# The second half's norm on GpSimd and its keys and values in plain fp32, ahead of a self attention on eight cores

## The chip, the cores and the metric

One Trainium2 chip, all 8 cores, one program on each. The time is that of the whole execution on the device in microseconds, which is that of its slowest core. TensorE (PE), VectorE (DVE), ScalarE (ACT), GpSimd (POOL) and SyncE (SP) run their own instruction streams and meet on semaphores.

## The reference

Two transformer blocks on x, shape (2, 1024, 256), fp32, 16 heads of 16:

```python
# block 0 (cross attention and MLP)
x = x + attention(layernorm(x, ln1) @ Wq, layernorm(ctx) @ Wkv) @ Wproj + bproj
x = x + gelu(layernorm(x, ln3) @ W1 + b1) @ W2 + b2
# block 1: self attention, cross attention, MLP
h = layernorm(x, ln1_g, ln1_b)
q, k, v = h @ sa_wq.T + sa_bq, h @ sa_wk.T + sa_bk, h @ sa_wv.T + sa_bv
x = x + softmax(q @ k.T / 4) @ v @ sa_wo.T + sa_bo        # per head, 1024 keys
x = x + cross_attention(layernorm(x, ln2)) ...
x = x + mlp(layernorm(x, ln3)) ...
```

## The kernel before

Each core owns 256 of the 2048 tokens (four cores share one sequence). As the self attention wants the keys and values of the whole sequence, each core computes block 0 for all 1024 tokens of its sequence, in two halves of 512 (c = 0, 1), its own tokens standing first, and from the self attention on only its own 256.

Products that must be exact are split: an fp32 operand is written as a high and a low part of type fp32r (WH and WL for weights, XTH and XTL for activations), and three products (high with high, high with low, low with high) take the place of one (`split_mm`, lines 405 to 407 of the profile). Other products are plain fp32 on fp32 tiles (XF, WF). The records of the trace show a plain fp32 product as two.

A half's way to keys, queries and values is a "front", here A1[0] and A1[1]: VectorE takes the statistics of X (lines 951, 954), GpSimd the reciprocal deviation `rstd` (1181, 1184), VectorE the norm into XA, four tiles of 128 x 256 (961), TensorE eight transposes (397), ScalarE the affine into XF, two of 128 x 512 (791), and the high part XTH (798), VectorE the low part XTL (970). Six ITEMS are key or query blocks; 4 and 5 are the two key blocks of half 1. Each is one product into a PSUM bank, then cut into three bf16 parts: `part1` on ScalarE (834), a residual on VectorE (994), `part2` on ScalarE (840), `part3` on GpSimd (1190). SP stores the parts to DRAM and loads them back, stacked, as STK (keys) and QS (queries). Values are `pe_values`, two pairs of token tiles for each half, evacuated by ScalarE (848) and given their bias by GpSimd (1203, `pool_values`).

The self attention runs in steps s from -8 to 34 on each engine in its own hand-written order. A "row" r is a group of four heads in one half of the keys. Step s makes two query-key products of full scores (line 676) for the row maxima, of which VectorE takes 16 (eight pairs of 128 x 1024, line 1130) ahead of step 0 and later ones one by one (1138); from step 0 on it also makes the transposed scores (691), ScalarE's exponentials (919) and, a step later, the values products (717). The maxima of a row are cut into bf16 parts on GpSimd (1177, 1224, in `pool_msplit`, four instructions), transposed by TensorE (726, row 0 in step -4), copied by ScalarE (929) and sent by a DMA on SP's queue (1295) into the rows of QS that the transposed scores read. Step 0 begins when the seventh pair of maxima is done, and its first full product needs the eighth.

In steps -7 to -2 TensorE has three products of no use after its own work (`pe_warm(3)`, line 381). In step -5 it transposes A1[1], whose norm VectorE does in step -6; VectorE's two XTL stand in step -4; in steps -4 and -3 stand items 4 and 5, after the step's products and row 0's transposes; in steps 1 and 3 the two pairs of values of half 1. GpSimd, in order: rstd of A1[1]; a wait for its norm; the parts of row 0's maxima (step -5); the values' bias of half 0 (step -4, after a wait for XTL of A1[1]); part3 of items 4 and 5; the parts of row 1 (step 0). ScalarE does part1 of both items and then part2 of both in step -3.

Weights come in 16 blocks of 512 columns. GpSimd rounds blocks 0 to 13 less the first into WH and WL (lines 1177, 1210) and copies the last ones into WF (1177), between the biases of block 0 and its MLP; blocks 10 and 12 are the self attention's key and value weights.

Of the kernel before, what the change touches and what calls it, by code (L numbers as in the profile page):

```python
# [73 lines left out]
def build(nc, x_d, ctx_d, w_d, wm_d, wc_d, cols_d, rows_d, out_d):  # L74
    es = ExitStack()
    with es:
# [11 lines left out]
        WL = sb("WL", [P, NSB, 512], F32R)  # L88
        WF = sb("WF", [P, NWB - NSB, 512], F32)
        XTH = sb("XTH", [P, 2, CT, CH], F32R)  # L90
# [164 lines left out]
        M0.append(front(TPC, TPC, 0, 0, "l0_ln3_w", "l0_ln3_b", mi=1))  # L255
        A1 = [front(0, TPC, 1, 0, "l1_ln1_w", "l1_ln1_b", mi=0), front(TPC, TPC, 0, 2, "l1_ln1_w", "l1_ln1_b", mi=1)]
        P1 = plain(0, OT, 0, xa=0)
# [16 lines left out]
        split = stage(w_high=NSB - 1, w_low=NSB - 1)  # L274
        full = stage(w_full=NWB - NSB)
        split1 = stage(w_high=MLPB, w_low=MLPB)
# [133 lines left out]
        def pe_item(pe, k):  # L410
# [7 lines left out]
                     ).then_inc(it["mm"].sem, 1)  # L418

        def tok_mm(f, blk, t, out):  # L420

            return split_mm(out, [(XTH[:, f.slot, ct, t * P:(t + 1) * P], XTL[:, f.slot, ct, t * P:(t + 1) * P],
                                   wsq(WH, blk, ct, 0, D), wsq(WL, blk, ct, 0, D)) for ct in range(CT)])
# [36 lines left out]
        def pe_values(pe, c, i, bank):  # L460
            f = A1[c]
            pe.wait_ge(*f["xl"].at(CT))
            pe.wait_ge(*split["w_low"].at(WB_SV))
            for t in (2 * i, 2 * i + 1):
                last = tok_mm(f, WB_SV, t, PS[:, bank, (t % 2) * D:(t % 2 + 1) * D])
            last.then_inc(vj[c]["vm"].sem, 1)
# [212 lines left out]
        def pe_self_step(pe, s):  # L679
# [27 lines left out]
            if 0 <= s - 1 < KPC * NR:  # L707
                rv, kv = divmod(s - 1, KPC)
                cv, qv = divmod(rv, NQ)
                pe.wait_ge(*C1["exped"].at(2 * s))  # L710
                if kv == 0:
                    pe.wait_ge(*C1["os"].at(rv))
                    if qv == 0:

                        join(pe, vj[cv], "vev")
                for i in range(QUAD):
                    last = nc.tensor.matmul(PS[VW * i:VW * i + VW, 6, 0:OWN],  # L717
                                            VWT[:, KPC * cv + kv, QUAD * qv + i, :],
                                            PT[:, (2 * (s - 1) + i // 2) % EXPS, (i % 2) * OWN:(i % 2 + 1) * OWN],
                                            start=(kv == 0), stop=(kv == KPC - 1))  # L720
                last.then_inc(C1["pv"].sem, 1)
            for r2 in range(NR):
                if s == turn_rows(r2):
# [455 lines left out]
        def pool_rstd(pool, f):  # L1179
# [5 lines left out]
                                    ).then_inc(f["rs"].sem, 1)  # L1185

        def pool_part3(pool, k):
            n = ITEMS[k][4]
# [111 lines left out]
        def _(sp):  # L1300
# [51 lines left out]
            rows1(0)  # L1352
            sp_store(sp, (4, 5))
            rows1(1)
# [15 lines left out]
        def _(pe):  # L1370
# [60 lines left out]
            for s in STEPS1:  # L1431
# [3 lines left out]
                pe_self_step(pe, s)  # L1435
                if -LEAD < s < -1:
                    pe_warm(3)
# [5 lines left out]
                if s == A1_TR + 1:  # L1443
                    join(pe, vj[0], "vcopied")
                    pe_norm_transposes(pe, A1[1])
                if s in A1_MM:
                    join(pe, A1[1], "xl")
                    pe_item(pe, 4 + A1_MM.index(s))
                if s in A1_V:
# [54 lines left out]
        def _(act):  # L1504
# [66 lines left out]
            for s in STEPS1:  # L1571
# [4 lines left out]
                act_self_step(act, s)  # L1576
                if s == A1_MM[1]:
                    for k in (4, 5):
                        act_part1(act, k)
                    for k in (4, 5):  # L1580
                        act_part2(act, k)
                if s == P1_HALF:

                    join(act, A1[1], "xl")
                    act_plain(act, P1, 0, OWN)
# [23 lines left out]
        def _(dve):  # L1609
# [78 lines left out]
            for s in STEPS1:  # L1688
                if s == A1_TR + 2:
                    dve_xl(dve, A1[1])  # L1690
                dve_self_step(dve, s)
                if s == A1_TR:
                    dve_norm(dve, A1[1], [(A1[0]["tr"], CT)])
                if s - 1 in A1_MM:
                    dve_res(dve, 4 + A1_MM.index(s - 1))
# [24 lines left out]
        def _(pool):  # L1720
# [23 lines left out]
            def weights(k):  # L1744
# [5 lines left out]
                if k >= NSB:  # L1750
                    pool_copy(WF[:, k - NSB, :], RAW[:, slot, :]).then_inc(full["w_full"].sem, 1)
                    return
                pool_weights(pool, split, -1, k, RAW[:, slot, :], k)
            pool.wait_ge(*cx[0]["c_ks"].at(CT))
            pool.wait_ge(s_hmask, 1)
# [34 lines left out]
            join(pool, split, "w_low")  # L1790
            join(pool, full, "w_full")
            nc.gpsimd.memset(VWT[:, :, :, HD:VW], 0.0).then_inc(s_vw, 1)
            pool.wait_ge(s_vw, 1)
            nc.gpsimd.memset(VWT[:, :, :, HD:OW], 1.0).then_inc(s_vw, 1)
            pool_rstd(pool, A1[1])
            join(pool, A1[1], "xn")
            def weights_mlp1(k):
# [3 lines left out]
            for s in STEPS1:  # L1801
                pool_self_step(pool, s)
                if s == turn_rows(0):
                    join(pool, A1[1], "xl")
                    for i in range(2):
                        pool_values(pool, 0, i)
                if s == A1_MM[1]:
                    pool_part3(pool, 4)
                    pool_part3(pool, 5)
                if s in A1_V:  # L1810
# [34 lines left out]

A1_TR, A1_MM, A1_V = -6, (-4, -3), (1, 3)

# [53 lines left out]
```

## Time and profile before

| | |
|---|---|
| median of 3 runs | 261.24 us (261.11 to 262.73) |
| profiled execution | 263.9 us |
| its spans, fastest and slowest core | 255.6 and 261.4 us |
| busy share, slowest core | PE 91%, DVE 55%, ACT 50%, POOL 38% |
| mean granted clock, slowest and fastest core | 0.966 and 0.991 |

The profile is of the slowest core, core 3. Its times count from the first instruction of the span. A row of the timeline is start, duration, engine, line, operation, output and inputs, count, and in brackets how long the engine was idle before it and what ended that. The chain of waits is the chain of work that ended last, one piece a row: start, duration, engine, what.

### The profile page before, as it was taken

The page shows a single profiled execution, that of the slowest core. Times are in us where ns is not written, and L with a number is a line of the kernel's source. Part 1 is how long each engine was busy: PE and PEld are TensorE (multiplying, and loading weights), DVE is VectorE, ACT ScalarE, POOL GpSimd, SP SyncE. Part 2 cuts the span into 40 slices and gives each one's busy share as a digit, 9 for nine tenths or more (in the row PEclk, how much of TensorE's full clock was granted, in tenths as well). Part 3 has the DMA queues.
Part 4 walks back from the last instruction along what each step waited for, and adds up shares of the span by engine and source line. Part 5 has one row for each costly group of instructions (what it writes and reads, how often), then busy time and mean ns, then how long its engine had stood idle before and what let it go on. Part 6 is the DMA issues. An engine that isn't in the chain of part 4 may idle for free.

```text
span 261.4 us, 4467 instructions; the slowest of 8 cores (255.6 to 261.4 us)
## 1 busy us (share of the span) xinstructions
PE 236.7 (91%) x1642; PEld 152.1 (58%) x1642; DVE 145.0 (55%) x281; ACT 131.5 (50%) x242; POOL 98.4 (38%) x158
## 2 busy tenths in 40 slices
PE   7599899897998999999999779999998889899994
PEld 5365332434566999978995336544443344676594
DVE  4555233344725856484629774667798335674531
ACT  0333455365537347447751443677886741264461
POOL 8142742608181059822001342454177603500300
PEclk9858999999979999999999997999999999999999
DMA  5990202040000000000395933450440000000001
GB/s 111 279 333 34 63 18 83 11 150 4 0 0 10 7 0 3 0 0 3 90 231 162 228 89 89 123 140 2 164 161 5 1 3 0 1 3 0 3 0 40
DMA packets 7175, 17.28 MB, mean 66 GB/s; under 512 B 1078, under 2 KB 4739, under 8 KB 6323
## 3 DMA queue, kind: packets, MB, share of 16 engines
q1 hardware_dynamic: 7155, 17.01, 23.4%
q8 instruction: 13, 0.21, 0.3%
q14 instruction: 7, 0.06, 0.1%
HBM read 14.63 MB, written 2.23 MB: 64 GB/s over the span
## 4 chain that ended last, share of the span: by engine, by line
PE 69%; DVE 14%; issue 6%; ACT 4%; DMA 3%; POOL 2%; DVEq 0%; SPq 0%; ACTq 0%; POOLq 0%
PE PS L405 6%; PE PS L406 5%; PE PS L407 5%; PE PS L717 5%; PE PS L691 4%; PE PS L397 4%; PE PS L676 4%; PE PS L561 4%; PE PS L547 4%; PE PS L590 3%; DVE nmax L1130 3%; PE PS L603 3%; PE PS L505 3%; PE PS L501 3%; PE PS L502 3%
## 5 line engine op out<-in xcount | busy, mean ns | idle before, releaser
L919 ACT ACTIVATE PTG<-PS 128x512 f32<-128x512 f32 x64 | 34.7, 596 | 4.2 <-PE PS L691 3.8
L1130 DVE TENSOR_REDUCE nmax<-PS 128x2 f32<-128x1024 f32 x24 | 29.0, 1220 | 6.2 <-PE PS L676 6.1
L1181 POOL TENSOR_SCALAR var_eps<-mv 128x4 f32<-128x4 f32 (+1 forms) x8 | 2.3, 283 | 78.4 <-DVE mv L954 33.9
L1035 DVE TENSOR_TENSOR GHL<-PTG,GHL 128x512 fp32r<-128x512 f32 (+1 forms) x23 | 16.4, 713 | 22.0 <-ACT GHL L862 22.0
L676 PE MATMUL PS<-STK,QS 112*128 112x512 bf16 x64 | 23.1, 384 | 1.9 <-DVE nmax L1130 1.8
L691 PE MATMUL PS<-QS,STK 115*128 115x256 bf16 x128 | 23.5, 275 | 1.2 <-DVE nmax L1130 1.2
L405 PE MATMUL PS<-XTH,WH 128*128 128x512 f32 (+1 forms) x58 | 21.5, 371 | 2.0 <-DVE XTL L970 2.0
L717 PE MATMUL PS<-PTG,VWT 128*32 128x256 f32 x256 | 20.9, 398 | 1.2 <-ACT OS L869 0.8
L1057 DVE TENSOR_REDUCE hmax<-PS 128x8 f32<-128x616 f32 x16 | 12.5, 797 | 16.6 <-PE PS L561 16.5
L885 ACT ACTIVATE PARTS<-PS 77x1024 f32<-77x1024 f32 x16 | 15.4, 1015 | 12.1 <-issue 10.6
L855 ACT ACTIVATE PTG<-PS,colv 128x512 f32<-128x512 f32 (+1 forms) x24 | 14.8, 618 | 12.8 <-PE PS L407 11.5
L406 PE MATMUL PS<-XTH,WL 128*128 128x512 f32 (+1 forms) x58 | 20.9, 360 | 0.0
L407 PE MATMUL PS<-XTL,WH 128*128 128x512 f32 (+1 forms) x58 | 20.7, 358 | 0.0
L501 PE MATMUL PS<-WH,GHL 128*128 128x256 f32 x78 | 19.8, 284 | 0.0
L502 PE MATMUL PS<-WL,GHL 128*128 128x256 f32 x78 | 19.7, 283 | 0.0
L1197 POOL TENSOR_TENSOR X<-X,rowv 128x256 f32<-128x256 f32 x22 | 17.2, 809 | 5.8 <-DVE XA L961 5.8
L862 ACT CAST GHL<-PTG 128x512 fp32r<-128x512 f32 (+1 forms) x23 | 12.8, 556 | 11.0 <-PE PS L505 10.4
L691 PEld LDWEIGHTS PS<-QS,STK 115*128 115x128 bf16 x128 | 10.6, 98 | 12.3 <-ACT PTG L919 3.5
L1210 POOL TENSOR_TENSOR WL<-VWT,WH 128x512 fp32r<-128x512 f32 x12 | 15.7, 1306 | 1.0
L502 PEld LDWEIGHTS PS<-WL,GHL 128*128 128x128 f32 x78 | 14.8, 189 | 0.6
L501 PEld LDWEIGHTS PS<-WH,GHL 128*128 128x128 f32 x78 | 14.7, 189 | 0.6
L1138 DVE TENSOR_REDUCE nmax<-PS 128x1 f32<-128x512 f32 x16 | 10.3, 686 | 7.2 <-PE PS L676 7.1
(175 smaller groups left out, 507.7 us busy)
## 6 DMA issues: line engine op xcount, KB each, us to landing
STK<-k_parts SPq DMA_DIRECT2D x8, 384.0 KB, 5.0
PARTS<-weights_mlp SPq DMA_DIRECT2D x2, 1024.0 KB, 5.0
VWT<-weights SPq DMA_DIRECT2D x1, 1792.0 KB, 14.3
VWT<-weights SPq DMA_DIRECT2D x3, 512.0 KB, 3.5
k_parts<-PARTS SPq DMA_DIRECT2D x12, 128.0 KB
QS<-q_parts SPq DMA_DIRECT2D x4, 384.0 KB, 6.7
X<-x SPq DMA_DIRECT2D x2, 512.0 KB, 8.9
rowv<-rows SPq DMA_DIRECT2D x1, 896.0 KB, 15.2
```

The lines of the kernel that those rows point to most:

```text
L405: nc.tensor.matmul(out, lh, rh, start=(k == 0), stop=False)
L406: nc.tensor.matmul(out, ll, rh, start=False, stop=False)
L407: last = nc.tensor.matmul(out, lh, rl, start=False, stop=(k == n - 1))
L501: nc.tensor.matmul(PS[:, 4 + t, 0:D], gh, w2(WH, h), start=(h == 0), stop=False)
L502: nc.tensor.matmul(PS[:, 4 + t, 0:D], gh, w2(WL, h), start=False, stop=False)
L676: nc.tensor.matmul(PS[:, smax_bank(m), :], QS[0:SK, c, QUAD * q + i, t * P:(t + 1) * P], STK[0:SK, c, QUAD * q + i, :], start=True, stop=T ...
L691: last = nc.tensor.matmul(PS[:, st_bank(s, e), (i % 2) * OWN:(i % 2 + 1) * OWN], STK[0:SKM, c, QUAD * q + i, kt * P:(kt + 1) * P], QS[0:SK ...
L717: last = nc.tensor.matmul(PS[VW * i:VW * i + VW, 6, 0:OWN], VWT[:, KPC * cv + kv, QUAD * qv + i, :], PT[:, (2 * (s - 1) + i // 2) % EXPS, ...
L919: nc.scalar.activation(PT[:, k % EXPS, :], PS[:, st_bank(s, e), :], ACT.Exp, scale=SCALE).then_inc(C1["exped"].sem, 1)
L1035: nc.vector.tensor_tensor(GL[:, i % GEL, 0:n], GF[:, i % 2, 0:n], GH[:, i % GEL, 0:n].bitcast(F32), ALU.subtract).then_inc(F["gl"].sem, 1)
L1130: nc.vector.tensor_reduce(nmax1[:, c, q, j:j + 2], PS[:, smax_bank(m):smax_bank(m) + 2, :], AX.X, ALU.max, negate=True).then_inc(C1["maxed ...
L1197: nc.gpsimd.tensor_tensor(X[:, t, :], X[:, t, :], nc_row, ALU.add).then_inc(tally.sem, 1)
```

## The change

- A1[1] is no longer split: no XTH and XTL of it. Its norm moves from VectorE (step -6) to GpSimd, right behind rstd (`pool_norm`).
- Items 4 and 5 and half 1's values are plain fp32 products on XF and on two plain copies of weight blocks 10 and 12, which GpSimd makes behind the split of each (WF grows by two blocks).
- Item 4 stands inside step -4, ahead of row 0's transposes; item 5 in step -2. `part1`, the residual, `part2` and `part3` of the two are taken one after the other.
- The values' bias of half 0 moves on GpSimd ahead of the parts of row 0's maxima.
- The fillers stand in steps -7 and -6 only.
- SP issues the three stores of item 4, then those of item 5.

```diff
-        A1 = [front(0, TPC, 1, 0, "l1_ln1_w", "l1_ln1_b", mi=0), front(TPC, TPC, 0, 2, "l1_ln1_w", "l1_ln1_b", mi=1)]
+        A1 = [front(0, TPC, 1, 0, "l1_ln1_w", "l1_ln1_b", mi=0),
+              front(TPC, TPC, 0, 2, "l1_ln1_w", "l1_ln1_b", mi=1, split=False)]
+        def pe_item_plain(pe, k):
+            f, _, m, _, n, bank, _ = ITEMS[k]
+            pe.wait_ge(*full["w_plain"].at(1))
+            for ct in range(CT):
+                pe.wait_ge(*f["xf"].at(ct + 1))
+                last = nc.tensor.matmul(PS[:, bank, 0:n], WF[:, NWB - NSB, ct * D + m * P:ct * D + (m + 1) * P],
+                                        XF[:, ct, 0:n], start=(ct == 0), stop=(ct == CT - 1))
+            last.then_inc(it["mm"].sem, 1)
 # pe_values, c == 1
+                    for ct in range(CT):
+                        last = nc.tensor.matmul(out, XF[:, ct, t * P:(t + 1) * P],
+                                                WF[:, NWB - NSB + 1, ct * D:(ct + 1) * D], start=(ct == 0),
+                                                stop=(ct == CT - 1))
 # pe_self_step, behind the step's products
+            if s == A1_MM[0]:
+                pe_item_plain(pe, 4)
+        def pool_norm(pool, f, last):
+            pool.wait_ge(*f["rs"].at(1))
+            pool.wait_ge(*last["tr"].at(CT))
+            for t in range(f.n):
+                nc.gpsimd.tensor_scalar(XA[:, f.xa, t, :], X[:, f.t0 + t, :], mv[:, f.mi, t, 0:1],
+                                        rstd[:, f.mi, t:t + 1], ALU.subtract, ALU.mult).then_inc(f["xn"].sem, 1)
 # SP
-            sp_store(sp, (4, 5))
+            sp_store(sp, (4,))
+            sp_store(sp, (5,))
 # TensorE
-                if -LEAD < s < -1:
+                if -LEAD < s < A1_TR + 1:
                     pe_warm(3)
-                if s in A1_MM:
-                    join(pe, A1[1], "xl")
-                    pe_item(pe, 4 + A1_MM.index(s))
+                if s == A1_MM[1]:
+                    pe_item_plain(pe, 5)
 # ScalarE
-                if s == A1_MM[1]:
-                    for k in (4, 5):
-                        act_part1(act, k)
-                    for k in (4, 5):
-                        act_part2(act, k)
+                if s in A1_MM:
+                    act_part1(act, 4 + A1_MM.index(s))
+                if s - 1 in A1_MM:
+                    act_part2(act, 4 + A1_MM.index(s - 1))
 # VectorE
-                if s == A1_TR + 2:
-                    dve_xl(dve, A1[1])
-                if s == A1_TR:
-                    dve_norm(dve, A1[1], [(A1[0]["tr"], CT)])
 # GpSimd
+                if k in (WB_SK, WB_SV):
+                    pool_copy(WF[:, NWB - NSB + (k == WB_SV), :], RAW[:, slot, :]).then_inc(full["w_plain"].sem, 1)
-            join(pool, A1[1], "xn")
+            pool_norm(pool, A1[1], A1[0])
+            for i in range(2):
+                pool_values(pool, 0, i)
-                if s == turn_rows(0):
-                    join(pool, A1[1], "xl")
-                    for i in range(2):
-                        pool_values(pool, 0, i)
-                if s == A1_MM[1]:
-                    pool_part3(pool, 4)
-                    pool_part3(pool, 5)
+                if s in A1_MM:
+                    pool_part3(pool, 4 + A1_MM.index(s))
-A1_TR, A1_MM, A1_V = -6, (-4, -3), (1, 3)
+A1_TR, A1_MM, A1_V = -6, (-4, -2), (1, 3)
```

## Rows read from the trace of the kernel before

**Rows 1.** The page: the span, and those of the cores.

```profile
span 261.4 us, 4467 instructions; the slowest of 8 cores (255.6 to 261.4 us)
```

**Rows 2.** Busy time by stretch: us, PE, PEld, DVE, ACT, POOL, clock, DMA share, GB/s.

```profile
175.00:190.00 15.00, 15.00 (x141) 6.81 (x141) 11.53 (x12) 12.16 (x27) 5.57 (x15) 1.00 0.31 96
```

**Rows 3.** The chain of waits, core 3, 138 to 160 us.

```profile
143.89 0.41 DVE XA L961
...
144.44 1.22 PE PS L397 x4
...
145.77 1.45 ACT XF L791 x2
...
149.85 0.23 PE PS L407
...
154.95 0.74 DVE PARTS L994
155.69 1.14 DVE nmax L1130
```

**Rows 4.** VectorE's timeline, core 3, from its first paired maxima.

```profile
140.49 3.48 DVE L1130 TENSOR_REDUCE nmax<-PS 128x2 f32<-128x1024 f32 x3 [0.25 <-PE PS L676]
...
148.96 1.22 DVE L1130 TENSOR_REDUCE nmax<-PS 128x2 f32<-128x1024 f32 x1
151.32 1.23 DVE L1130 TENSOR_REDUCE nmax<-PS 128x2 f32<-128x1024 f32 x1 [1.14 <-PE PS L676]
```

**Rows 5.** GpSimd's timeline, core 3, 140 to 152 us.

```profile
140.61 1.02 POOL L1184 TENSOR_TENSOR rstd<-var_eps,half 128x4 f32<-128x4 f32 x1
146.58 0.20 POOL L1177 TENSOR_SCALAR nparts<-nmax 128x8 bf16<-128x8 f32 x1 [4.96 <-DVE nmax L1130]
...
147.44 0.20 POOL L1224 TENSOR_TENSOR nparts<-nres,nparts 128x8 bf16<-128x8 f32 x1
149.12 2.52 POOL L1203 TENSOR_TENSOR VWT<-VWT,rowv 128x512 f32<-128x512 f32 x2 [1.48 <-DVE XTL L970]
```

**Rows 6.** TensorE's timeline, core 3, step -5 and steps 1 and 2.

```profile
143.34 0.81 PE L381 MATMUL PS<-KSC,identb 128*128 128x512 bf16 x3
...
159.27 1.08 PE L717 MATMUL PS<-PTG,VWT 128*32 128x256 f32 x8
...
160.36 0.58 PE L405 MATMUL PS<-WH,XTH 128*128 128x256 f32 x1
...
162.47 0.28 PE L407 MATMUL PS<-WL,XTH 128*128 128x256 f32 x1
```

**Rows 7.** Busy time by stretch, columns as in rows 2; the last is core 0's.

```profile
146.00:149.00 3.00, 1.50 (x7) 0.32 (x5) 1.65 (x4) 2.39 (x5) 0.81 (x4) 1.00 1.00 235
155.00:157.00 2.00, 0.42 (x3) 0.17 (x4) 1.82 (x3) 1.12 (x2) 1.29 (x2) 1.00 0.41 119
158.00:162.00 4.00, 3.87 (x22) 2.38 (x22) 1.96 (x4) 1.54 (x4) 0.43 (x3) 0.57 0.28 91
...
152.00:155.00 3.00, 3.00 (x17) 1.01 (x14) 2.49 (x4) 1.79 (x3) 0.79 (x5) 0.50 0.42 131
```

**Rows 8.** The chain of waits, fp32 products; below it, a GpSimd copy by form.

```profile
36.08 1.92 PE PS L547 x4
...
238.51 0.87 PE PS L435 x4
...
L1177 POOL TENSOR_SCALAR WH<-VWT 128x512 fp32r<-128x512 f32 x12 | 7.9, 654 | 1.4 <-DVE XA L961 1.2
```

**Rows 9.** Timelines of GpSimd and of VectorE around the first layer's MLP.

```profile
77.82 1.27 POOL L1210 TENSOR_TENSOR WL<-VWT,WH 128x512 fp32r<-128x512 f32 x1
...
114.29 0.55 POOL L1181 TENSOR_SCALAR var_eps<-mv 128x4 f32<-128x4 f32 x1 [4.33 <-DVE mv L954]
...
78.50 1.74 DVE L970 TENSOR_TENSOR XTL<-XF,XTH 128x512 fp32r<-128x512 f32 x2 [0.64 <-ACT XTH L812]
...
119.85 1.29 DVE L970 TENSOR_TENSOR XTL<-XF,XTH 128x512 fp32r<-128x512 f32 x2 [1.90 <-ACT XTH L798]
```

More of the change, by code:

```diff
@@ L88, in build @@
         WL = sb("WL", [P, NSB, 512], F32R)
-        WF = sb("WF", [P, NWB - NSB, 512], F32)
+        WF = sb("WF", [P, NWB - NSB + 2, 512], F32)
         XTH = sb("XTH", [P, 2, CT, CH], F32R)
@@ L274, in build @@
         split = stage(w_high=NSB - 1, w_low=NSB - 1)
-        full = stage(w_full=NWB - NSB)
+        full = stage(w_full=NWB - NSB, w_plain=2)
         split1 = stage(w_high=MLPB, w_low=MLPB)
@@ L461, in pe_values @@
             f = A1[c]
-            pe.wait_ge(*f["xl"].at(CT))
-            pe.wait_ge(*split["w_low"].at(WB_SV))
-            for t in (2 * i, 2 * i + 1):
-                last = tok_mm(f, WB_SV, t, PS[:, bank, (t % 2) * D:(t % 2 + 1) * D])
+            if c == 0:
+                pe.wait_ge(*f["xl"].at(CT))
+                pe.wait_ge(*split["w_low"].at(WB_SV))
+            else:
+                pe.wait_ge(*f["xf"].at(CT))
+                pe.wait_ge(*full["w_plain"].at(2))
+            for t in (2 * i, 2 * i + 1):
+                out = PS[:, bank, (t % 2) * D:(t % 2 + 1) * D]
+                if c == 0:
+                    last = tok_mm(f, WB_SV, t, out)
+                else:
+                    for ct in range(CT):
+                        last = nc.tensor.matmul(out, XF[:, ct, t * P:(t + 1) * P],
+                                                WF[:, NWB - NSB + 1, ct * D:(ct + 1) * D], start=(ct == 0),
+                                                stop=(ct == CT - 1))
             last.then_inc(vj[c]["vm"].sem, 1)
@@ L1576, in _ @@
                 act_self_step(act, s)
-                if s == A1_MM[1]:
-                    for k in (4, 5):
-                        act_part1(act, k)
-                    for k in (4, 5):
-                        act_part2(act, k)
+                if s in A1_MM:
+                    act_part1(act, 4 + A1_MM.index(s))
+                if s - 1 in A1_MM:
+                    act_part2(act, 4 + A1_MM.index(s - 1))
                 if s == P1_HALF:
-                    join(act, A1[1], "xl")
+                    join(act, vj[1], "vm")
                     act_plain(act, P1, 0, OWN)
@@ L1790, in _ @@
             join(pool, split, "w_low")
-            join(pool, full, "w_full")
+            join(pool, full, "w_full w_plain")
             nc.gpsimd.memset(VWT[:, :, :, HD:VW], 0.0).then_inc(s_vw, 1)
```

## The prediction

> **What bounds the kernel now.** I read the spans first: the profiled execution took 263.9 us, its slowest core spans 261.4 us, its fastest 255.6 [rows 1]; so 2.5 us lie around the span. The median of the runs is 261.24 us. I make the sum in the profiled execution and take its difference off the median, as the change touches none of what lies around the span.
>
> TensorE is busy 91% of the span, and in the body of the self attention it is never idle: 15.00 of 15.00 us from 175 to 190 [rows 2]. So what the lead (steps -8 to 0) gains or loses goes to the end one to one, as every later step hangs on TensorE. Next the chain of waits between 140 and 160 us: it leaves TensorE and goes norm on VectorE at 143.89, transposes 144.44, the affine on ScalarE 145.77, then, at 154.95, the residual of the second key block, and the eighth paired maximum at 155.69, whose end at 156.83 lets the next query-key product go [rows 3]. The reader is to see that two chains cross: the keys of half two, and eight paired maxima on VectorE.
>
> VectorE's own timeline shows how they cross: three maxima take 3.48 us from 140.49, so 1.16 each when fed back to back, but the norm stands ahead of the fourth, both XTL ahead of the fifth (148.96), and the sixth starts only at 151.32 [rows 4]. Eight maxima and two residuals of 0.74 [rows 3] would need 8 x 1.16 + 1.48 = 10.8 us: 151.3 instead of 156.8. Some 5.5 us is the most that VectorE's order can give back.
>
> **The change, part by part.** *Norm on GpSimd.* rstd ends at 140.61 + 1.02 = 141.63 [rows 5]. The trace has no norm there. Lower bound: a one-input copy of 512 columns took 0.65 on average [rows 8], some 0.6 undisturbed, and short ones 0.20 [rows 5], so 256 columns some 0.4 at 0.20 + half of 0.4. Upper bound: the two-input bias add, 2.52 us for two of 512 columns [rows 5], which is 0.63 for 256 if it scales, and as no operand per partition has been seen on GpSimd I allow 1.0. I take 0.4, the row of the same operation: four end at 143.2. Upper end: 145.6.
> TensorE has the products of step -5 behind it at 143.34, where three fillers stand [rows 6]; now it starts the transposes there. Eight take 1.0: 144.4. ScalarE's two affines (1.45) [rows 3] end at 145.5, against 147.22. The two XTH copies and both XTL go.
>
> *First key product ahead of row 0's transposes, in plain fp32.* Two fp32 products of 512 columns took 1.92 us in four records at the full clock [rows 8], and take double at the half; the six split products follow each other at 0.23 [rows 3], 1.4 with 0.2 for the first to come through. So +0.3 an item. After the step's two products (to 144.85) item 4 runs 144.85 to 146.8. It stands ahead of the transposes for which GpSimd must have the maxima in parts. Before, these ran 146.58 to 147.64 [rows 5]. Now GpSimd has norm, then the two value bias adds (2.52), then the parts (1.07): 143.2 + 2.5 + 1.1 = 146.8, the fourth maximum being there by 145.1. TensorE hardly waits, but the bias adds now stand ahead of the parts, so each us that the norm is longer comes through in full from here. Row 0's DMA is issued behind its transposes and so some 0.8 us sooner; the second half's key and query loads queued before it still fill the DMA engines (share 1.00 from 146 to 149 [rows 7]), and step 0 needs it only at 151.3: hidden, with little to spare.
>
> *What VectorE does then.* Maxima 3 and 4 end at 145.1 and 146.3; 5 waits for TensorE, which comes past the transposes at 147.0: its products end 147.45. So maximum 5 (counted from 0) ends at 148.7, first residual 149.4, maxima 6 and 7 150.6 and 151.85, against 156.83. Item 5, now in step -2, runs 147.9 to 149.8, in cover of these. The second residual now stands behind maximum 7: 152.6, then ScalarE's second part 153.3, and only then the first exponential. That is the new latest wait. Exponentials 153.3 to 154.4, then the first values product at 154.9, where before it ran at 159.27 [rows 6]: **-4.4 us**.
>
> *Values of half two in plain fp32.* Two pairs. Each was 12 split products; the first stood from 160.36 to 162.6 [rows 6], 2.25 us, most of it at the half clock. Now 4 fp32 products of 256 columns; two took 0.87 [rows 8], so 1.74 at full clock, 3.4 at half. The second pair (1.54 before, estimated from the first's fast half) costs +0.2. The first: -0.5 to +1.2; I take **+0.6**, sum **+0.8**.
>
> *The clock.* TensorE's grant was 0.57 on average from 158 to 162 us, most of it the lower level (1.2 GHz), after TensorE had been idle for most of 155 to 157; that cost some 4 x 0.43 = 1.7 us. The fastest core shows one such stretch at the same work, 0.50 from 152 to 155 of its own time [rows 7]. Now 12 fillers (0.81 for three with the last one's way through [rows 6], some 3 us in all) go between steps -5 and -2; TensorE does other things then, but from 150.3 to 153.9 it has only about 0.9 us of work. I expect the stretch to come again, with the first values, and to cost the same: **0**. Bounds: -1.7 if it doesn't come, +2.9 (below) if it comes ahead of item 5.
> A rule of the Trainium skill, in "TensorE: Matmul & The Clock Gate", section "HAM oscillation", says that idle stretches between bursts send the clock back to half and each burst then starts cold. The trace agrees with its direction [rows 7]; the sum takes it as no change, and by the rule alone, with the fillers gone, it would be the third rival.
>
> *Two plain weight copies on GpSimd.* The one behind block 10 falls at 79.1, in TensorE's wait for XTL of the first MLP half. There the two XTL took 1.74 beside GpSimd's 1.27 us subtraction, and 1.29 where GpSimd was idle [rows 9]. The copy makes the second XTL share too: 0 to +0.6; **+0.5**. It is on the path, since TensorE is busy from there on. The Trainium skill, "SBUF — State Buffer", on the shared port pair: VectorE with two SBUF inputs and GpSimd lock each other out for a whole instruction. By that the second XTL would wait for a whole copy, 0.6; the sum would be 0.1 more. The copy behind block 12 and its stretch, about 1 us, fits in GpSimd's 4.33 us idle before 114.29 [rows 9]: 0; without that cover +1.
>
> *The rest.* Stores of item 4 now go before those of item 5, SP's queue being free after row 0: the keys of half two are needed only at step 8, some 12 us after the stores. SP waits longer for item 5's last part (about 154.5) with row 1's DMA behind it; row 1's parts follow it on GpSimd anyway, near 155.8, before TensorE asks at 155.9. 0; if it comes late, 1:1.
>
> Sum: -4.4 + 0.8 + 0 + 0.5 = -3.1 us. 263.9 becomes 260.8, and 261.24 becomes **258.1 us**.
>
> **The rivals.** *GpSimd is the new chain* (259.9): its norm takes about 0.8 an instruction, not 0.4; the values' bias and the parts come 1.6 to 1.8 us later, TensorE waits in step -4, VectorE idles behind it. Gain 1.3. For it: the two-input add comes to 0.63 at this size undisturbed [rows 5], and here VectorE works beside it. Against it: the norm reads one tensor, and VectorE's maxima read PSUM. From 1.2 us an instruction nothing would be left.
> *The half clock goes away* (256.4): TensorE's emptiest stretch was 155 to 157; with an evener lead the grant stays 1.00. -3.1 - 1.7. Against it: 0.9 us of work in 3.6.
> *Slower or nothing: the half clock comes ahead of item 5* (261.0 to 262): the mechanism is the missing fillers between steps -5 and -2. At half, item 5 takes 3.4, not 1.9, and the two steps' products 0.9 more: maximum 7 ends 2.4 later, the values run all at half (+0.5 more): -3.1 + 2.9, and over 261.24 if a second low stretch follows (+1 or more): 262. It decides from a fall before 148 us. Against it: the grant stayed 1.00 through 146 to 149, where TensorE was idle for half of the time [rows 7].
> *It doesn't reach the end* (261.5): the lead is shorter but step 0 waits for row 0's DMA, or step 8 for the keys. For it: loads fill the DMA engines before it; against: the gap of 3 us and of 12.
>
> **How the numbers follow.** A difference under 1% (2.6 us) is about what a measurement of this kernel can't tell from no change. Forecast (257.0 to 259.2) 0.46; GpSimd's chain 0.22; no half clock 0.12; slower's mechanism 0.12 (half of it over 261.24, a third over 263.9); not reaching the end 0.08. Faster by over 1% is below 258.6: 0.55; within 1%: 0.40; slower: 0.05. The range goes from 255.9, the lost half clock with XTL untouched, to 261.6, the last rival; it leaves out some 0.1.
>
> **What would show it.** In the profile after: four GpSimd norms near 0.4; item 4 beginning some 4 us earlier relative to the first maximum; the eighth maximum some 11.4 us after the first's start (16.3 before); the first values product 14.4 us after it (18.8 before); one stretch at half clock; the first XTL pair of the MLP near 2.2. Wrong if GpSimd's norm passes 0.8, if TensorE waits for row 0's parts, or if a second half-clock stretch appears.

## The result: slower, and the profile after

The changed kernel takes 266.31 us (median of 4), beside 261.18 for the kernel before: ratio 1.0137, 95% interval 1.0089 to 1.0184. I had forecast 258.1, with a range from 255.9 to 261.6. The quotient of the two medians is 1.020; either way the changed kernel is slower. Ratios, here and below, are made from undisturbed executions alone (in some, the cores of one die run at a lower clock throughout), while a median takes in all.

The spans first (core, span, mean granted clock), changed kernel:

```profile
core 2: 263.7 us, clock 0.955
core 3: 256.4 us, clock 0.993
core 4: 256.7 us, clock 0.993
...
core 6: 263.8 us, clock 0.954
```

The fastest core spans 256.4 us, 0.8 more than before (255.6 in [rows 1]); the slowest spans 263.8, 2.4 more. The time is that of the slowest.

GpSimd's timeline of the slowest core, changed kernel, which answers to [rows 5]:

```profile
140.45 1.02 POOL L1207 TENSOR_TENSOR rstd<-var_eps,half 128x4 f32<-128x4 f32 x1
141.58 4.84 POOL L1214 TENSOR_SCALAR XA<-X,mv,rstd 128x256 f32<-128x256 f32 x4
146.38 2.51 POOL L1233 TENSOR_TENSOR VWT<-VWT,rowv 128x512 f32<-128x512 f32 x2
148.98 0.20 POOL L1200 TENSOR_SCALAR nparts<-nmax 128x8 bf16<-128x8 f32 x1
...
149.85 0.20 POOL L1254 TENSOR_TENSOR nparts<-nres,nparts 128x8 bf16<-128x8 f32 x1
```

Here is the first miss: the four norms take 4.84 us, one starting every 1.21 us. I had taken 0.4, and named a norm past 0.8 as a sign of being wrong. With the bias adds behind them the parts of row 0's maxima end at 150.05, 9.7 us after the first paired maximum began, where they ended 7.2 us after it before. TensorE's timeline of the same core shows who waits:

```profile
144.06 0.33 PE L398 MATMUL PS<-identf,XA 128*128 128x128 f32 x1 [0.61 <-POOL XA L1214]
145.27 0.33 PE L398 MATMUL PS<-identf,XA 128*128 128x128 f32 x1 [0.88 <-POOL XA L1214]
146.47 0.76 PE L398 MATMUL PS<-identf,XA 128*128 128x128 f32 x5 [0.88 <-POOL XA L1214]
147.07 0.60 PE L697 MATMUL PS<-STK,QS 112*128 112x512 bf16 x2
147.84 3.53 PE L426 MATMUL PS<-XF,WF 128*128 128x512 f32 x4 [0.17 <-ACT XF L814]
151.30 0.23 PE L749 MATMUL PS<-identb,nparts 128*24 128x128 bf16 x1
...
152.33 1.88 PE L426 MATMUL PS<-XF,WF 128*128 128x512 f32 x4
...
160.00 1.08 PE L738 MATMUL PS<-PTG,VWT 128*32 128x256 f32 x8
160.85 0.31 PE L749 MATMUL PS<-identb,nparts 128*24 128x128 bf16 x1
161.10 3.75 PE L484 MATMUL PS<-WF,XF 128*128 128x256 f32 x8
...
173.95 0.64 PE L738 MATMUL PS<-PTG,VWT 128*32 128x256 f32 x8
```

Three times the transposes wait for the next norm; then item 4 takes 3.53 us where item 5, products of the same size, takes 1.88; the first pair of values takes 3.75. The stretches of that core and of core 3 say why (us, PE, PEld, DVE, ACT, POOL, granted clock, DMA share, GB/s). Core 6:

```profile
143.00:147.00 4.00, 1.64 (x10) 0.92 (x9) 1.95 (x2) 0.08 (x1) 4.00 (x4) 1.00 1.00 214
147.00:151.00 4.00, 3.83 (x9) 1.33 (x6) 1.23 (x1) 1.36 (x2) 2.70 (x6) 0.58 1.03 247
158.00:165.00 7.00, 6.82 (x26) 4.01 (x27) 1.56 (x3) 2.18 (x6) 1.62 (x5) 0.52 0.38 106
```

Core 3:

```profile
139.50:143.50 4.00, 1.65 (x10) 0.93 (x9) 1.92 (x2) 0.11 (x1) 4.00 (x4) 1.00 1.02 225
143.50:147.50 4.00, 3.53 (x13) 1.32 (x12) 1.29 (x2) 2.01 (x4) 2.67 (x6) 1.00 1.04 243
154.50:161.50 7.00, 6.91 (x52) 4.15 (x52) 3.46 (x6) 3.38 (x7) 1.75 (x4) 1.00 0.64 170
```

Both cores' TensorE is starved alike (1.64 and 1.65 of 4 us, GpSimd busy for all 4), yet core 6's grant then falls near the 1.2 GHz level (0.58, and again 0.52 for seven us at the values) and core 3's stays at 1.00. This is the second miss: I had counted on one such stretch, and five of the eight cores have two.

VectorE, core 6, answers to [rows 4]: the maxima are in time up to the fourth; then VectorE starves behind TensorE, idle for 2.83 and 3.17 us:

```profile
140.33 4.62 DVE L1153 TENSOR_REDUCE nmax<-PS 128x2 f32<-128x1024 f32 x4 [0.25 <-PE PS L697]
147.78 1.23 DVE L1153 TENSOR_REDUCE nmax<-PS 128x2 f32<-128x1024 f32 x1 [2.83 <-PE PS L697]
152.17 1.23 DVE L1153 TENSOR_REDUCE nmax<-PS 128x2 f32<-128x1024 f32 x1 [3.17 <-PE PS L697]
```

**A measure of the lead.** Cores and executions differ by several us through the clock of the first 80 us, and that hides the lead: in the two profiles the cores were at half clock there for 0 to 13.7 us, and the first paired maximum starts between 134.9 and 140.6 us. So for each core I take two marks from its timelines: the start of the first paired maximum (140.33 here, 140.49 in [rows 4]) and the start of the sixth values product (173.95 here; 171.56 on core 3 before). Their distance is 31.07 us there and 33.62 here. What remains of the span behind the lead is nearly the same on all 16 cores of the two profiles, 89.2 to 90.1 us. The time at half clock is summed from stretches of 1 us over the lead.

| kernel | norm of half two | item 4 starts | first values product | lead, eight cores | us at half clock in the lead, cores |
|---|---|---|---|---|---|
| before | VectorE | +8.7 | +18.7 to 19.1 | 30.8 to 31.2 | 3.4 on all eight |
| changed | GpSimd, 4.84 us | +7.5 (+7.9 on one) | +17.7 to 19.8 | 29.6 to 33.7 | 0 on two, 3.4 on one, 6.8 on two, 10.2 on three |

Where the clock held (cores 3 and 4), the changed kernel's lead is 1.4 us shorter than core 3's before; where it was at half for 10.2 us it is 2.5 longer. The slowest cores of both kernels start the lead at the same time (140.3 and 140.6 us, 140.5 before), so the 2.4 us more of span lie in the lead.

### The profile page after: what moved, and what is told of

Read it like the earlier page. It is cut to its first block, busy times and chain, and to the rows that moved or that the text cites. A ratio compares the mean times of both kernels' runs of the same rounds, so it can differ in the third digit from the quotient of the medians.

```text
span 263.8 us, 4417 instructions; the slowest of 8 cores (256.4 to 263.8 us)
## 1 busy us (share of the span) xinstructions
PE 237.9 (90%) x1618; PEld 151.3 (57%) x1618; DVE 142.7 (54%) x275; ACT 130.5 (49%) x240; POOL 104.9 (40%) x164
## 4 chain that ended last, share of the span: by engine, by line
PE 65%; DVE 14%; issue 8%; POOL 5%; ACT 4%; DMA 2%; DVEq 0%; SPq 0%; ACTq 0%; POOLq 0%
PE PS L406 4%; PE PS L407 4%; PE PS L408 4%; PE PS L738 4%; PE PS L582 4%; PE PS L712 4%; PE PS L568 4%; PE PS L398 3%; PE PS L611 3%; PE PS L624 3%; PE PS L526 3%; PE PS L522 3%; PE PS L523 3%; PE PS L697 3%; DVE nmax L1153 3%
## 5 line engine op out<-in xcount | busy, mean ns | idle before, releaser
L1153 DVE TENSOR_REDUCE nmax<-PS 128x2 f32<-128x1024 f32 x24 | 28.9, 1220 | 10.4 <-PE PS L697 10.4
L1080 DVE TENSOR_REDUCE hmax<-PS 128x8 f32<-128x616 f32 x16 | 12.5, 798 | 16.6 <-PE PS L582 16.5
L406 PE MATMUL PS<-XTH,WH 128*128 128x512 f32 (+1 forms) x54 | 19.7, 365 | 1.9 <-DVE XTL L993 1.9
L878 ACT ACTIVATE PTG<-PS,colv 128x512 f32<-128x512 f32 (+1 forms) x24 | 14.8, 618 | 13.1 <-PE PS L408 12.6
L407 PE MATMUL PS<-XTH,WL 128*128 128x512 f32 (+1 forms) x54 | 19.3, 357 | 0.0
L408 PE MATMUL PS<-XTL,WH 128*128 128x512 f32 (+1 forms) x54 | 19.2, 356 | 0.0
L712 PEld LDWEIGHTS PS<-QS,STK 115*128 115x128 bf16 x128 | 10.9, 99 | 14.6 <-ACT PTG L942 4.8
L1240 POOL TENSOR_TENSOR WL<-VWT,WH 128x512 fp32r<-128x512 f32 x12 | 15.7, 1306 | 1.0
## 6 DMA issues: line engine op xcount, KB each, us to landing
VWT<-weights SPq DMA_DIRECT2D x1, 1792.0 KB, 14.8
```

The costliest lines, as they stand in the source:

```text
L406: nc.tensor.matmul(out, lh, rh, start=(k == 0), stop=False)
L407: nc.tensor.matmul(out, ll, rh, start=False, stop=False)
L408: last = nc.tensor.matmul(out, lh, rl, start=False, stop=(k == n - 1))
L712: last = nc.tensor.matmul(PS[:, st_bank(s, e), (i % 2) * OWN:(i % 2 + 1) * OWN], STK[0:SKM, c, QUAD * q + i, kt * P:(kt + 1) * P], QS[0:SK ...
L1153: nc.vector.tensor_reduce(nmax1[:, c, q, j:j + 2], PS[:, smax_bank(m):smax_bank(m) + 2, :], AX.X, ALU.max, negate=True).then_inc(C1["maxed ...
```

## The experiments

Each is the changed kernel with the edit shown, unless said otherwise. Ratios are to the kernel before on the same chip. Beside these runs its median was 262.35 us (norm on VectorE, the norm with subtract and multiply on constants, the two with fillers put back), 263.41 (the last two kernels) and 263.58 (the others), not 261.2 as above: the ratios compare, the times don't. Leads come from one profiled execution of each kernel.

**Norm on VectorE again.**

```diff
-            pool_norm(pool, A1[1], A1[0])
             for i in range(2):
                 pool_values(pool, 0, i)
+            join(pool, A1[1], "xn")
@@ VectorE, behind dve_self_step
+                if s == A1_TR:
+                    dve_norm(dve, A1[1], [(A1[0]["tr"], CT)])
```

> The changed kernel with the norm of half two back on VectorE in step -6, and the bias of half one's values on GpSimd ahead of its wait for that norm; all else as changed. Theory 1, the GpSimd norm (4 x 1.21 us in the changed kernel, where I had put 0.4) is what turned the gain into a loss: item 4 then starts 6.1 us after the first paired maximum (7.5 changed, 8.7 before), the first values product 16.0 after it (17.7 to 19.8 changed, 18.7 to 19.1 before), the sixth near 28.5 to 29.5 on all cores (29.6 to 33.7 changed, 30.8 to 31.2 before), the time 259.4. Rival, the fillers' loss and the clock do it: the first values product comes earlier, but a second stretch at half clock stands on most cores, the sixth values product comes at 31 or later and the time is 261.5 or more.

Ratio 0.998 (0.9933 to 1.0027), 261.61 us. Item 4 at +6.2, first values product at +16.0 on four cores: as theory 1 had it. Their lead is 28.0. But on the other four the grant was at half for 6.8 us and the lead is 30.6 to 30.9. Core 0, one of these, then core 4:

```profile
146.00:149.00 3.00, 1.34 (x7) 0.43 (x6) 3.00 (x5) 1.28 (x3) 1.15 (x1) 1.00 0.30 83
149.00:156.00 7.00, 6.33 (x23) 3.71 (x24) 2.04 (x4) 2.55 (x6) 1.92 (x5) 0.53 0.37 101
```

```profile
149.00:152.00 3.00, 1.04 (x6) 0.45 (x6) 3.00 (x5) 1.29 (x4) 1.15 (x1) 1.00 0.52 130
152.00:159.00 7.00, 6.39 (x47) 3.50 (x51) 3.64 (x6) 4.64 (x10) 3.20 (x6) 1.00 0.47 137
```

Core 0 had more work than core 4 in the 3 us ahead (1.34 beside 1.04) and fell all the same. So the theory and its rival each hold a part: the norm's place takes away the loss, and the clock eats the gain.

**The norm with constants.** It leaves the norm out of the computation: constants stand in place of the mean and the deviation.

```diff
-                nc.gpsimd.tensor_scalar(XA[:, f.xa, t, :], X[:, f.t0 + t, :], mv[:, f.mi, t, 0:1],
-                                        rstd[:, f.mi, t:t + 1], ALU.subtract, ALU.mult)
+                nc.gpsimd.tensor_scalar(XA[:, f.xa, t, :], X[:, f.t0 + t, :], 0.0, 1.0, ALU.subtract, ALU.mult)
```

> The changed kernel with the GpSimd norm on two constants, 0 and 1, in place of the mean and the deviation of each partition: the norm is left out of the computation. Theory 1a, the operand of each partition is what costs 1.21 us: an instruction takes 0.35 to 0.45, as the plain copy of this kind. Rival 1b, VectorE's maxima or anything beside it slow GpSimd down: it stays at 1.2. Under 1a item 4 starts 4.4 to 5 us after the first paired maximum and the first values product 14.4 to 15, with at most one stretch at half clock there.

Theory 1a falls: 1.07 us an instruction. The operands of each partition account for 0.15 of 1.22. Item 4 starts at +6.8. Four cores were never at half (lead 28.9), two were for 6.8 us (31.5) and two for 10.2 (33.1 and 33.2). The profiled execution took 263.22 us.

**Multiply and add with constants.** Again without the norm; the edit is shown against the last kernel.

```diff
-                                        0.0, 1.0, ALU.subtract, ALU.mult)
+                                        1.0, 0.0, ALU.mult, ALU.add)
```

> The changed kernel with the GpSimd norm as a multiply by 1 and an add of 0, the operations of its plain copies, in place of subtract and multiply with each partition's mean and deviation: the norm is left out of the computation. With subtract and multiply of constants an instruction took 1.05 us, with the operands of each partition 1.21. Theory 1c, the subtract is what is slow on GpSimd: 0.35 to 0.45 an instruction. Rival 1b, the place is what is slow (VectorE's maxima beside it, or fp32 tiles of X and XA): 1.0 to 1.1 again.

An instruction takes 0.41 us. The three forms so far in the groups by form (mean ns behind the busy us), each from its own kernel. Changed:

```profile
L1214 POOL TENSOR_SCALAR XA<-X,mv,rstd 128x256 f32<-128x256 f32 x4 | 4.8, 1220 | 0.1
```

Constants, subtract and multiply:

```profile
L1214 POOL TENSOR_SCALAR XA<-X 128x256 f32<-128x256 f32 x4 | 4.2, 1072 | 0.1
```

Constants, multiply and add:

```profile
L1214 POOL TENSOR_SCALAR XA<-X 128x256 f32<-128x256 f32 x4 | 1.5, 407 | 0.1
```

Same place, same tiles, same company, another pair of operations: a factor of 2.6. The place (1b) is out. It is also the run of my forecast's own condition, a norm of 0.4: item 4 at +4.5 (+4.4 forecast), the eighth maximum's end at +11.4 (as forecast), the first values product at +14.3 to 15.2 (+14.4 forecast), and one time of 258.11 beside 263.58. The lead is 26.3 to 26.5 on six cores that were never at half, and 27.4 and 28.2 on two that were for 3.4 us; the forecast, which kept one such stretch, makes it 31.07 - 4.4 + 0.8 = 27.5.

This run shows one wait more. Core 3, TensorE, the first transposed scores of step 0:

```profile
149.71 0.38 PE L712 MATMUL PS<-QS,STK 115*128 115x256 bf16 x2 [2.80 <-issue]
```

They start 12.54 us after the first paired maximum, though the seventh had ended at +10.27. ("issue" stands where the profile shows nothing that ended the idle time.) They also wait for row 0's DMA, whose last packet, by the semaphore updates of the trace, landed at +12.45. All eight cores waited for it: it landed at +11.4 to +12.6, and the scores started 0.09 us behind each time.

**The norm as multiply and add.**

```diff
+            nc.gpsimd.tensor_scalar(nmr[:, 0], mv[:, f.mi, :, 0], -1.0, 0.0, ALU.mult, ALU.add)
+            nc.gpsimd.tensor_tensor(nmr[:, 1], nmr[:, 0], rstd[:, f.mi, :], ALU.mult)
...
-                                        rstd[:, f.mi, t:t + 1], ALU.subtract, ALU.mult)
+                nc.gpsimd.tensor_scalar(XA[:, f.xa, t, :], X[:, f.t0 + t, :], rstd[:, f.mi, t:t + 1],
+                                        nmr[:, 1, t:t + 1], ALU.mult, ALU.add)
```

> The changed kernel with the same norm on GpSimd written as x times the deviation plus minus mean times deviation, the last from two small instructions more (some 0.6 us). Theory 1c: four instructions of 0.35 to 0.6 end 3.6 to 4.2 us after the first paired maximum (6.1 changed), item 4 starts at 5.5 to 6, the first values product at 15 to 15.7 and the sixth at 27.5 on cores without a half clock. Rival 1b: four of 1.2, item 4 at 8.1, the sixth values product at 30 to 34.

```profile
L1220 POOL TENSOR_SCALAR XA<-X,rstd,nmr 128x256 f32<-128x256 f32 x4 | 2.2, 554 | 0.1
```

Ratio 0.9908 (0.9864 to 0.9952), 260.61 us: item 4 at +5.5, first values product at +16.0 to 16.5 (15 to 15.7 expected), lead 28.4 to 30.3. Every core was at half for 3.4 or 6.8 us, all of it from +13.6 on; none fell at item 4.

**The fillers put back** in steps -5 to -2, norm still on GpSimd, and the same with the norm on VectorE.

```diff
-                if -LEAD < s < A1_TR + 1:
+                if -LEAD < s < -1:
                     pe_warm(3)
```

> The changed kernel with the fillers of steps -5 to -2 put back. Theory 2, it was the missing fillers that let the clock fall to half from some 143 us of the slowest cores' time: item 4 then runs in 1.9 us on all cores (3.5 on three of them now), the sixth values product comes 30 to 31 us after the first paired maximum on all, the time is 263. Rival, TensorE is starved by the GpSimd norm and the fillers, which all go in front of waits, change it little or only stand in the way: half-clock stretches on as many cores as now, each step's products 0.65 later, 266 to 268.

> Both: norm on VectorE and fillers in steps -7 to -2, all else as changed. If the clock needs the fillers: all cores at 1.00 until step 0, the sixth values product 29 to 30 us after the first paired maximum, 0.6 to 1.7 later than without fillers where no core falls, but earlier than there where one does; time 259 to 260. If it doesn't need them: the same stretches at half clock as without them, and 1 to 1.7 us later, 261.

With the norm on GpSimd: ratio 1.0064 (1.0022 to 1.0107), 264.3 us. The grant is at half for 3.4 us on seven cores and 6.8 on one, and the lead is 32.2 to 32.6 and 33.5 (30 to 31 expected): evener, and slower than the changed kernel where its clock held. The fall at item 4 still comes on seven cores, where I expected it on none, so the fillers didn't cure that; of the second stretches, five in the changed kernel, they left one. With the norm on VectorE: ratio 1.0001 (0.996 to 1.0041), 262.1 us, lead 29.6 on three cores without half clock and 30.8 to 30.9 on five with 3.4 us. The fillers cost 1.6 us of the lead where the clock holds (29.6 against 28.0) and save 3.4 us of half clock at most. They stand where TensorE isn't waiting. In the second run no core fell ahead of step 0 and the leads of 29.6 are as I expected, but there is no gain in the ratio (259 to 260 us expected).

**Fillers only where TensorE waits**, norm on VectorE.

```diff
-                if -LEAD < s < A1_TR + 1:
+                if -LEAD < s < A1_TR + 2 or s == -1:
                     pe_warm(3)
+                if s == 0:
+                    pe_warm(5)
```

> Norm on VectorE, and fillers only where TensorE waits anyway: three in each of steps -7 to -5, three in step -1, five after step 0's products. Without any of the last eleven the grant fell on four cores of eight for 6.8 us in the lead (sixth values product at 30.6 to 30.9 us after the first paired maximum against 28.0 on the cores where it stayed). If these stretches come from TensorE's idle time ahead of the first values: at most two cores fall, most have the sixth values product at 28.0 to 28.3, time 258.5. If the fillers' place or number doesn't matter: as many cores fall as before, 261.5.

Ratio 0.9886 (0.9816 to 0.9956), 260.76 us, four executions. The grant is 1.00 through the lead on all eight cores, and the lead is 28.0 on all. Item 4 at +6.2 and first values product at +16.0 (+16.25 on one) as without these fillers: they cost nothing. Core 3, the stretches that answer to those of the first experiment:

```profile
153.00:156.00 3.00, 2.17 (x12) 0.92 (x11) 3.00 (x5) 1.28 (x3) 1.23 (x2) 1.00 0.30 81
156.00:163.00 7.00, 6.91 (x54) 3.51 (x51) 3.65 (x7) 4.64 (x10) 2.98 (x6) 1.00 0.57 160
```

TensorE is busy for 2.17 of the 3 us ahead of the first values, not 1.0 to 1.3.

**The kernel before with the two weight copies alone.**

```diff
+                if k in (WB_SK, WB_SV):
+                    pool_copy(WF[:, NWB - NSB + (k == WB_SV), :], RAW[:, slot, :])
```

> The kernel before with the two plain weight copies on GpSimd and nothing else. My step: they lengthen the two XTL of the first MLP half where the cores started slowly, from 1.29 to 1.8 to some 2.1 to 2.7, and nothing where those ran earlier; the lead of the self attention as before, the sixth values product at 30.8 to 31.2. Rival: they also push something in the first MLP on GpSimd, and the MLP is longer on all cores.

The lead is that of before on seven cores (30.8 to 31.2; the eighth was at half for 6.8 us, 31.8), the XTL pair takes 1.6 to 2.1 us, and the one time is 261.76 beside 263.58. No loss to be seen. In the changed kernel itself, VectorE and then GpSimd of core 6:

```profile
78.01 2.06 DVE L993 TENSOR_TENSOR XTL<-XF,XTH 128x512 fp32r<-128x512 f32 x2 [0.64 <-ACT XTH L835]
```

```profile
78.47 1.06 POOL L1200 TENSOR_SCALAR WF<-VWT 128x512 f32<-128x512 f32 x1
```

The copy meets the second XTL as forecast (2.06 against 1.74 in [rows 9]), 0.3 us and not 0.5.

**Both repairs, and the residual moved.** The first is the multiply-and-add norm with the placed fillers. The second adds:

```diff
@@ VectorE
-                if s - 1 in A1_MM:
-                    dve_res(dve, 4 + A1_MM.index(s - 1))
+                if s == A1_MM[0] + 1:
+                    dve_res(dve, 4)
+                if s == 0:
+                    dve_res(dve, 5)
@@ ScalarE: part2 of item 5, GpSimd: its part3, both in step 1
@@ GpSimd: the values' bias of half 0 in step -4; SP
             sp_store(sp, (4,))
-            sp_store(sp, (5,))
             rows1(1)
+            sp_store(sp, (5,))
```

> Both repairs on the changed kernel: the GpSimd norm as multiply and add with each partition's operands, and the placed fillers (steps -7 to -5, -1, five after step 0). Each alone gave 0.991 and 0.989 of the time before. If the clock was all that held the multiply-and-add norm back (its cores had the sixth values product at 28.4 to 30.3 us after the first paired maximum, all with one or two stretches at half clock): 27.0 to 27.6 on all cores, time 0.984 to 0.987. Rival, the norm's and the fillers' gains are the same few us of waiting: 28 and 0.989.

> As the last, and the second residual and its second part moved behind the first two single maxima and the first exponentials (VectorE step 0, ScalarE and GpSimd step 1), the bias of half one's values on GpSimd back behind the parts of row 0's maxima, SP's row 1 DMA ahead of item 5's stores, two fillers after step 0. If the residual behind the eighth paired maximum is the latest wait ahead of the exponentials, as my forecast had it: the first values product 14.3 to 14.8 us after the first paired maximum (16 now), the sixth at 26 to 26.5, the time 0.98. Rival, the work only moves: row 1's parts, the values' bank or the stores come late in steps 1 to 4 and the sixth values product stays at 27 to 28.

Ratios 0.9817 (0.9781 to 0.9854), 258.7 us, and 0.9799 (0.9766 to 0.9833), 258.28 us; the kernel before took 263.41 there. The first has no half clock on any core, where the same norm without these fillers had it on all eight, and a lead of 27.5 to 27.7. That is 0.5 less than with the norm on VectorE and the same fillers (28.0), so moving the norm, once it is cheap, is worth 0.5 us of the lead; in the ratios the two intervals overlap. The second has 26.3 to 26.7 on six cores, 27.2 on one and 29.7 on one. Its first values product is at +14.6 on four cores, where the first's is at +15.5. Core 1, VectorE: the single maxima follow the eighth paired one, and the residual, 0.74, comes behind two of them.

```profile
145.79 2.35 DVE L1155 TENSOR_REDUCE nmax<-PS 128x2 f32<-128x1024 f32 x2
148.70 1.29 DVE L1163 TENSOR_REDUCE nmax<-PS 128x1 f32<-128x512 f32 x2 [0.56 <-PE PS L699]
149.90 0.74 DVE L1019 SCALAR_TENSOR_TENSOR PARTS<-PS,colv,PARTS 128x512 f32<-128x512 f32 x1
```

The two late cores waited for row 0's DMA, as in the run with multiply and add on constants. It landed at +11.4 to +14.1, each time 0.09 us ahead of the first transposed scores, with the seventh maximum over at +11.2; the core of 27.2 had it at +13.1, the core of 29.7 (core 3) last:

```profile
151.06 0.58 PE L714 MATMUL PS<-QS,STK 115*128 115x256 bf16 x2 [2.81 <-issue]
```

Its 3.4 us at half clock began 0.1 us before the DMA landed, after 2.6 us without work for TensorE. The fillers that this kernel has less stand behind step 0's products, and so behind this wait. Against the core of 27.2 the scores start 1.0 us later and the first values product 2.5; the other 1.5 fit the half clock.

The intervals of the two ratios overlap: that the second kernel is the faster of the two is seen in the lead of seven cores, not in the time. Both beat the kernel before and the changed one.

## Why the prediction was wrong, step by step

- **The norm on GpSimd, term "0.4 an instruction".** This step failed. It measured 1.22, outside even my upper end of 1.0. I took the price from the nearest row of the same instruction, a copy written as multiply and add [rows 8], and bounded it by data volume and by the operands of each partition. Of the 0.81 between 0.41 (multiply and add with constants) and 1.22, the operands make 0.15 (0.41 to 0.55, and 1.07 to 1.22); the pair of operations, which I didn't consider, makes 0.66 (0.41 to 1.07, and 0.55 to 1.22). With the norm at 0.41 item 4 comes within 0.1 us of the forecast, and the first values product, on the six cores whose clock held, within 0.5.
- **The point from which the gain is gone.** I had "from 1.2 us an instruction nothing would be left". There, cores whose clock held still had 1.4 us, about the 1.7 that a half-clock stretch costs and that I had counted on as staying.
- **The clock, term "0".** This failed too. I expected the one stretch of before to come again on all cores. What came was 0 to 10.2 us at half clock in the changed kernel, different from core to core; with the norm at 0.41 the stretch stayed away on six cores, which was my rival "the half clock goes away". The norm and the clock together give the slowest cores' lead: 26.3 with the norm at 0.41 and the clock held, 29.65 with the norm at 1.22 and the clock held (+3.35), 33.6 with 10.2 us at half (+3.95), where I had 27.5. The rival "ahead of item 5" described the mechanism (TensorE starved between steps -5 and -2, item at 3.5 us, all values at half) and gave it 0.12; it occurred, but at item 4, on six of eight cores. I read its condition as the missing fillers. With the fillers back it still came on seven cores; without them it came on six, four, none and none as the GpSimd norm took 1.22, 1.07, 0.55 and 0.41, and on one with the norm on VectorE. So it follows the wait for GpSimd's norms; but the kernel before with the two copies alone had it on one core too.
- **VectorE's order, term "-4.4".** Right in the run with 0.41 us norms: the eighth maximum ended at +11.40, forecast 11.4. The new latest wait, the residual behind that maximum, fits the last run: 0.9 us less to the first values product and 1.2 less of the lead. That run moved other work too, and 0.25 of the 0.9 had come by the end of the eighth maximum; so the residual's share is at most 0.65 of it.
- **Row 0's DMA, term "hidden, with little to spare".** This failed as well, without deciding the result. I had step 0 need it at 151.3, which is +10.8, and gave it no price, though on core 3 of the kernel before it landed at +11.6 (+10.7 to +13.4 over the cores), well before step 0 asked at +14.6. In the changed kernel, whose norms made everything later, it held up one core, by 0.3 us. With the norm at 0.41 it held up all eight, by 1.2 to 2.4 us at the first transposed scores; the first values product came at +14.3 where it had landed by +11.8, and at +14.8 where it landed at +12.4 and the clock held. This was the condition of my last rival, at 0.08.
- **The values.** The pairs measure 3.75 us at half and 1.99 in full, with 3.4 and 1.74 forecast. The step with the second pair is 3.4 us long, 3.1 before: +0.3 where I had +0.2.
- **The copies.** +0.3 on the slowest cores, +0.5 forecast. On cores 3 and 4 the pair of XTL took 2.66 and 2.71 us, beyond my bound of +0.6, but these were not the slowest. The second copy is hidden: from 80 to 138 us TensorE was busy for 57.3 of 58 us, 57.2 before.
- **From one core to the time.** I took one core's chain as the time's. It is the slowest of eight, and the cores of before agree within 0.4 us in the lead: there it is the same. In the changed kernel the lead spreads over 4 us, and the time is the worst sum of when a core starts its lead and how long that is: cores 2 and 6 had 13.7 us at half clock before the lead and 10.2 in it; core 5, with as long a lead but no half clock before it, spans only 258.2.

The Trainium skill, "GPSIMD Engine Reference", in its engine selection, has GpSimd roughly at line rate for elementwise work with one input. The multiply and add at 0.41 us agrees, beside 0.41 for VectorE's norm of the same size [rows 3]; the subtract and multiply at 1.07 does not, and the measurement decides.

Open: why one core's grant falls and its neighbour's doesn't after the same starving (core 6 and core 3 above), and why GpSimd is slow for subtract and multiply; neither operation was run alone in this instruction, so it isn't known whether one of the two or their order costs it. In the two-tensor instruction a subtract of 512 columns (1.27, [rows 9]) costs as much as an add (2.52 for two, [rows 5]).

## What to carry to other kernels

Before an operation moves to another engine, find a row of the same pair of operations there, not only of the same instruction and size; where there is none, try rewriting it into the pair that has one (x times a plus b for x minus m, times r). Look at every core's grant around a wait of TensorE: a gain that makes TensorE wait in a new place can be paid back by the clock on some cores, and the time takes the slowest core. Put fillers where TensorE is already waiting; there they cost nothing, and in both kernels that had all eleven every core kept full clock through the lead, while in front of its work they cost 1.6 us. When a change makes a step sooner, read from every core of the trace when the DMAs that the step needs have landed: one that was hidden can become the last wait.

## What the runs showed of the hardware that I had not expected

- GpSimd, 128 x 256 fp32, one input: 0.41 us for multiply and add with constants, 0.55 with operands of each partition; 1.07 and 1.22 for subtract and multiply. The pair of operations costs 0.66 and the operands 0.15, each whatever the other is.
- VectorE's paired maxima from PSUM and GpSimd's norms did not slow each other: four maxima took 4.62 us, 1.16 each, beside GpSimd's norms of 1.22 us, and the fourth norm, with no maximum beside it, took 1.22 too.
- The same program after the same 1.64 us of work in 4 us kept the full clock on one core and fell to half on another; over the lead, 0, 3.4, 6.8 and 10.2 us at half clock stood side by side in one execution, worth 4 us between the best and the worst core.
- Issuing row 0's DMA sooner did not always land it sooner. Issued at +11.2 to +11.6 (six cores of the changed kernel) its last packet landed 2.0 to 2.1 us later. Issued at +6.9, while other transfers filled the DMA engines (share 1.04 from 144 to 148 us on core 3 of the run with multiply and add on constants), it landed 4.5 to 5.7 us later, at +11.4 to +12.6. In the kernel before it was issued at +7.9 and landed at +10.7 to +13.4.
